# Four graph layers on one core: later evacuations and smaller cuts in the nucleus layer, the dot layer's weights folded there and its front taken tile by tile

## The diff under test

In the nucleus: the row maximum is negated in the reduction itself; the two bounds of the interval become two more columns of the threshold tables, and the copy of the goal is dropped. ScalarE takes its evacuations one pass (the first two transposed groups half a pass) later. The weights Wq and Wk are loaded into the place of U, folded by TensorE in round 0, scaled out by ScalarE, and stored in DRAM; M and Wv are loaded after the last R product. In the dot front the fold is gone, loads have a first chunk of one tile, and each engine goes tile by tile.

```diff
+            for k in range(KD + 1):
+                sp.wait_ge(fold_moved, k + 1)
+                sp.dma_start(fold_dram[k, :, :], xas[:, k % 2]).then_inc(fold_stored[k % 2], 16)
             load_u(0)
...
+                if g == 2 * T:
+                    sp.wait_ge(r_done, 2 * T)
+                    sp.dma_start(Wv[:, :, :], wv_dram).then_inc(next_in, 16)
+                    sp.dma_start(M[:, :, :], fold_dram[0:KD, :, :].rearrange("k p d -> p k d")).then_inc(next_in, 16)
...
+            def fold_biases():
+                pe.wait_ge(scaled, 2)
+                pe.wait_ge(fold_moved, KD)
...
                 if i + 3 < T:
                     logits(g + 3)
+                if g == 0:
+                    fold(2)
+                    fold(3)
+                    fold_biases()
...
             for g in range(3):
                 logits(g)
+            fold(0)
+            fold(1)
...
-                n = own.put(nc.vector.tensor_reduce(mx[u], lbank, AX.X, ALU.max))
-                own.wait(n)
-                nc.vector.tensor_scalar(nmax[u], mx[u], -1.0, None, ALU.mult).then_inc(nmax_ready, 1)
+                nc.vector.tensor_reduce(nmax[u], lbank, AX.X, ALU.max, negate=True).then_inc(nmax_ready, 1)
...
-                own.put(nc.vector.tensor_scalar(high, tables[u][:, PLUS, HALVINGS:], end * (1 + SLACK), None, ALU.mult))
-                own.put(nc.vector.tensor_copy(aim, goal[u]))
-                n = own.put(nc.vector.tensor_scalar(low, tables[u][:, PLUS, HALVINGS:], (1 - SLACK) / end, None, ALU.mult))
-                own.wait(n)
...
                     if n < len(passes):
-                        sums(*passes[n])
+                        ramps(*passes[n])
+                    if n == 6 and i >= 1:
+                        move_turned(g - 1, 0)
+                        move_turned(g - 1, 1)
+                    if n < len(passes):
+                        signs(*passes[n])
                     if n == 0 and i == 0:
                         exps(g + 2)
+                    if g == 0 and 2 <= n <= KD + 2:
+                        move_fold(n - 2)
                     if n == 1 and g == T:
                         move_post(END, 1)
-                    if n == 0 and i >= 2:
+                    if n == 1 and i >= 2:
                         move_xa(g - 2)
-                    if n == 1 and i >= BEHIND:
+                    if n == 2 and i >= BEHIND:
                         move_post(j, 0)
                         move_post(j, 1)
-                    if n == 3 and i >= BEHIND and g < T:
+                    if n == 4 and i >= BEHIND and g < T:
                         move_keys(j)
-                    if n in (5, 6) and i >= 1:
-                        for half in range(2):
-                            move_turned(g - 1, 2 * (n - 5) + half)
+                    if n == 6 and i >= 1:
+                        move_turned(g - 1, 2)
+                        move_turned(g - 1, 3)
...
+    QUERY = TC + 1
...
+            for t in range(T + 2):
+                if t < T:
+                    statistics(t)
+                if 0 <= t - 1 < T:
+                    output(t - 1)
+                if t < T:
+                    scale(t)
+                if 0 <= t - 1 < T:
+                    scale_of_output(t - 1)
+                if 0 <= t - 2 < T:
+                    move(t - 2)
...
             for t in range(T):
                 turn(t)
                 if t:
                     project(t - 1)
-                if t and t % TC == 0:
-                    queries(t // TC - 1)
+                if t >= QUERY:
+                    queries(t - QUERY)
             project(T - 1)
-            queries(QUARTERS - 1)
+            for n in range(T - QUERY, T):
+                queries(n)
```

More of the change, by code:

```diff
@@ L944, in nucleus_steps @@
     small = core.take(56, m.free)
[L945 to L952, removed]
+    nmax, Z, goal, got, f, s, r, y, d, rS = ([small[:, SLOTS * n + u:SLOTS * n + u + 1] for u in range(SLOTS)]
+                                             for n in range(10))
+    all_, left, S = (small[:, n:n + 1] for n in range(48, 51))
+    LOW, HIGH, COLS = HALVINGS + 1, HALVINGS + 2, HALVINGS + 3
     first, *tables = (core.take(3 * COLS).rearrange("p (k h) -> p k h", k=3) for _ in range(1 + SLOTS))
@@ L958, in nucleus_steps @@
     last_xaT = core.take(D).rearrange("p (k n) -> p k n", k=KD)
+    bq, bk, tb = (core.take(KD) for _ in range(3))
+    base = core.take(1)
+    Wq, Wk = U[:, 0], U[:, 1]
+    SCALE = 1.0 / float(D) ** 0.5
+    Wv, M = (core.take(KD * D, n * KD * D).rearrange("p (k d) -> p k d", k=KD) for n in (2, 3))
+    fold_in, scaled, fold_done, fold_moved, next_in = (sem(n) for n in (
+        "fold_loaded", "scaled", "folded", "fold_moved", "next_weights_loaded"))
+    fold_stored = [sem(f"fold_stored{u}") for u in range(2)]
     l_done, nmax_ready, e_ready, mid_ready, acc_ready = (sem(n) for n in ("logits", "minus_max", "exp", "mid", "s_sums"))
@@ L1109, in r_product, with fold @@
                     done.then_inc(r_done, 1)
+            def fold(k):
+                if k == 0:
+                    pe.wait_ge(fold_in, 64)
+                if k >= 2:
+                    pe.wait_ge(fold_moved, k - 1)
+                accumulate(nc, core.bank(4 + k % 2), [(Wq[:, o, k * P:(k + 1) * P], Wk[:, o]) for o in range(KD)]) \
+                    .then_inc(fold_done, 1)
+            def fold_biases():
+                pe.wait_ge(scaled, 2)
+                pe.wait_ge(fold_moved, KD)
+                accumulate(nc, core.bank(4), [(bk[:, o:o + 1].broadcast_to([P, P]), Wq[:, o]) for o in range(KD)])
+                for k in range(KD):
+                    accumulate(nc, core.bank(5)[:, k:k + 1], [(Wk[:, o, k * P:(k + 1) * P], bq[:, o:o + 1])
+                                                              for o in range(KD)])
+                accumulate(nc, core.bank(5)[:, KD:KD + 1], [(bq[:, o:o + 1].broadcast_to([P, P]), bk[:, o:o + 1])
+                                                           for o in range(KD)]).then_inc(fold_done, 1)
             def turn(g, groups):
                 pe.wait_ge(a_ready, g + 1)
+                if g == 0:
+                    pe.wait_ge(fold_moved, KD + 3)
                 if Begun.halves:
@@ L1272, in constants @@
                     value *= middle
-                    for h in range(COLS):
+                    for h in range(HALVINGS + 1):
                         n = own.put(nc.vector.memset(first[:, k, h:h + 1], value))
@@ L1276, in constants @@
                             value *= spread(h)
+                    end = ratio(HALVINGS - 1)
+                    for h, factor in ((LOW, (1 - SLACK) / end), (HIGH, end * (1 + SLACK))):
+                        n = own.put(nc.vector.memset(first[:, k, h:h + 1], value * factor))
                 own.wait(n)
@@ L1296, in halve @@
                 mid_at[g, h + 1] = mid.put(nc.vector.scalar_tensor_tensor(
-                    ahead, f[u].broadcast_to([P, HALVINGS - h]), 1 / ratio(h) / spread(h), ahead, ALU.add, ALU.mult))
+                    ahead, f[u].broadcast_to([P, COLS - 1 - h]), 1 / ratio(h) / spread(h), ahead, ALU.add, ALU.mult))
             def halve_by_sums(g, h):
@@ L1336, in find_cut @@
                 own.wait(last["c"])
-                last["d"] = own.put(nc.vector.scalar_tensor_tensor(B[:, :], C[:, 0:N], aim, B[:, :], ALU.is_ge, ALU.mult))
+                last["d"] = own.put(nc.vector.scalar_tensor_tensor(B[:, :], C[:, 0:N], goal[g % SLOTS], B[:, :],
+                                                                   ALU.is_ge, ALU.mult))
             def cut(g):
@@ L1372, in first_round @@
                     sum_y(END)
+                if g == 0 and k == 6:
+                    dve.wait_ge(fold_in, 64)
+                    nc.vector.tensor_scalar(bk[:, :], bk[:, :], SCALE, None, ALU.mult).then_inc(scaled, 1)
+                    nc.vector.tensor_scalar(bq[:, :], bq[:, :], 1.0, None, ALU.mult).then_inc(scaled, 1)
             def later_round(g, k):
@@ L1447, in move_xa @@
                 act.wait_ge(rs_ready, g + 1)
+                if g < 2:
+                    act.wait_ge(fold_stored[g], 16 * len(range(g, KD + 1, 2)))
                 if g >= 2:
@@ L1525, in _, with nucleus_out_and_dot_front @@
             post(T + END)
-def nucleus_out_and_dot_front(core, m, y_dram, x_dram, gamma_dram, beta_dram, weights, biases):
+    return Wv, M, tb, base
+def nucleus_out_and_dot_front(core, m, folded, y_dram, x_dram, gamma_dram, beta_dram, wrow_dram, bv_dram):
     nc = core.nc
     sem = lambda n: core.sem(f"df_{n}")
-    Wq, Wk, Wv, M = (core.take(KD * D, n * KD * D).rearrange("p (k d) -> p k d", k=KD) for n in range(4))
+    Wv, M, tb, base = folded
     hT = core.take(T * D, T * D).rearrange("p (k n) -> p k n", k=KD)
@@ L1543, in nucleus_out_and_dot_front @@
     bv = core.take(D, m.free)
-    crow, base = core.take(T), core.take(1)
-    bq, bk, tb = (core.take(KD) for _ in range(3))
+    crow = core.take(T)
```

(170 more changed lines are left out.)

98 lines of the change are left out of this document (26 added, 72 removed).

## The program it belongs to

```python
h = relu(layernorm(x))                       # before each layer
# layer 1, nucleus: two steps
logits = (Xa @ W1) @ W2 @ (Xa @ W3).T
A = softmax of the top-p part (p = 0.9) of each row of softmax(logits)
Xf = R @ Xf                                  # R: adjacency + I, rows scaled
Xa = A @ Xa
Z  = Z + (Xf @ U1[s] + Xa @ U2[s])
x  = x + layernorm(h + Z) * gamma + beta
# layer 2, dot attention
h = relu(layernorm(x))
q, k, v = h @ Wq.T + bq, h @ Wk.T + bk, h @ Wv.T + bv
z = q @ k.T / sqrt(512) * adj                # zeros become -10000
x = x + relu(softmax(z) @ v)
```

## Baseline

| what | value |
|---|---|
| time, median of three | 3631.74 us |
| the profiled execution: time / span | 3636.1 / 3634.3 us |
| step two of the nucleus, 1700 to 2200 us: TensorE / VectorE / ScalarE busy | 479.52 / 488.01 / 447.67 us |
| granted TensorE clock there | 1.00 |
| rounds there, by the scans counted | 12 |
| dot front: first load issued | 2357.30 us |
| dot front: 28 matmuls of 128x512 in one run of TensorE | 12.18 us |
| VectorE's operation on 128x512 in the dot front | 0.69 us |

### Profiler output for the unedited kernel

How to read it: one execution, slowest core, us unless ns; L and a number is a source line. 1 busy time by engine, 2 the same in 40 slices (tenths; PEclk the granted TensorE clock), 3 DMA queues, 4 the chain that set the end, 5 groups by cost and what they waited for, 6 DMA issues and landing times. The chain is left out here.

```text
span 3634.3 us, 40413 instructions
## 1 busy us (share of the span) xinstructions
PE 3217.2 (89%) x15000; PEld 1379.7 (38%) x15000; DVE 2665.1 (73%) x3768; ACT 2097.4 (58%) x2241; POOL 530.8 (15%) x274
## 2 busy tenths in 40 slices
PE   7799999785899998887999998869999997899978
PEld 3222222352444444433444444334444443222226
DVE  4699999669999999859999999262333334488854
ACT  2577777337888888438989986122111112477743
POOL 1266676230000000000000000020000000011100
PEclk9899999896899999988999999989999999999989
DMA  6110000220111112132111111130111105000011
GB/s 156 37 35 23 35 35 23 82 59 9 24 29 29 30 30 32 30 107 64 29 35 43 45 35 35 34 123 11 53 44 44 43 32 114 27 25 23 23 64 46
DMA packets 118915, 163.17 MB, mean 45 GB/s; under 512 B 38568, under 2 KB 72232, under 8 KB 113640
## 3 DMA queue, kind: packets, MB, share of 16 engines
q1 hardware_dynamic: 81152, 136.29, 11.0%
q0 software_dynamic: 37632, 25.17, 4.7%
HBM read 157.05 MB, written 29.56 MB: 51 GB/s over the span
## 5 line engine op out<-in xcount | busy, mean ns | idle before, releaser
L204 PE MATMUL banks<-arena 128*128 128x512 f32 (+5 forms) x3024 | 945.8, 466 | 76.6 <-DMA arena<-L_Wk 22.6
L1426 ACT ACTIVATE arena<-arena 128x2048 uint8<-128x2048 f32 x480 | 955.6, 1998 | 46.3 <-DVE arena L1306 38.0
L650 PE MATMUL banks<-arena 128*32 128x512 f32 x7168 | 812.3, 600 | 65.0 <-DVE arena L529 45.2
L204 PEld LDWEIGHTS banks<-arena 128*128 128x128 f32 (+3 forms) x3024 | 453.3, 174 | 520.3 <-issue 427.3
L1288 DVE SCALAR_TENSOR_TENSOR arena<-arena 128x2048 bf16<-128x2048 f32 x272 | 640.0, 2353 | 1.1
L1135 PE MATMUL banks<-arena 128*128 128x512 f32 x1024 | 471.4, 620 | 57.6 <-ACT arena L1441 57.6
L650 PEld LDWEIGHTS banks<-arena 128*32 128x32 f32 x7168 | 207.1, 110 | 635.6 <-issue 386.7
L394 ACT ACTIVATE banks<-arena 128x1024 f32<-128x1024 f32 x330 | 369.2, 1119 | 124.0 <-DVE arena L529 120.4
L1106 PE MATMUL banks<-arena 128*128 128x512 bf16 (+1 forms) x1280 | 420.1, 479 | 0.0
L529 DVE SCALAR_TENSOR_TENSOR arena<-banks,arena 128x1024 f32<-128x1024 f32 x330 | 388.1, 1218 | 12.9 <-PE banks L650 0.8
L520 DVE SCALAR_TENSOR_TENSOR arena<-arena 128x2048 f32<-128x2048 f32 x144 | 334.3, 2328 | 74.0 <-PE banks L650 52.7
(11 more groups left out here) (174 smaller groups left out, 2525.4 us busy)
## 6 DMA issues: line engine op xcount, KB each, us to landing
arena<-adjT POOLq DMA_DIRECT2D x48, 512.0 KB, 14.1
arena<-c SPq DMA_DIRECT2D x24, 1024.0 KB, 4.7
arena<-adjT SPq DMA_DIRECT2D x16, 1024.0 KB, 6.4
arena<-adj SPq DMA_DIRECT2D x16, 1024.0 KB, 5.0
arena<-x SPq DMA_DIRECT2D x12, 1024.0 KB, 13.6
x<-arena SPq DMA_DIRECT2D x32, 256.0 KB, 2.0
y<-arena SPq DMA_DIRECT2D x32, 256.0 KB, 2.4
arena<-L_U SPq DMA_DIRECT2D x4, 1024.0 KB, 8.5
```

What stands on the lines that cost most here:

```text
L204: last = nc.tensor.matmul(out, lhsT, rhs, start=(n == 0), stop=(n == len(pairs) - 1))
L650: last = nc.tensor.matmul(sums(par, b)[i * Q:(i + 1) * Q, :], Vs[:, par, jt, b * Q:(b + 1) * Q], tile_[:, i * BANK:(i + 1) * BANK], start= ...
L1426: nc.scalar.activation(out[g % 2][:, :], Es[u][:, :], func, bias=tables[u][:, MINUS, h:h + 1], accum_out=total[u]).then_inc(acc_ready, 1)
```

## Timing with the edit

New time over old: 0.9857, so faster.

The changed kernel takes 3579.62 us (median of four, 3578.56 to 3582.65), the kernel before 3632.01 us beside it: 0.9857 of the time, 95% interval 0.9844 to 0.9871, or 52.4 us less. The profiled execution has a span of 3577.2 us.

The account below looks back on a forecast made before the run. The prediction took TensorE, first late, as the dot front's limit, and VectorE as busy 488 of 500 us in step two. Savings of 36 + 7 + 14 less 7 lost made 50 us: 3582 us, range 3558 to 3606.

Parts of the forecast that it names:

- Step one: Nucleus, step one: evacuating one pass later frees about half of the waits, some 14 us saved in 14 rounds.
- VectorE's four dropped small operations: Nucleus, step two: VectorE loses four operations of about 0.15 us a block; 0.5 us net in 15 rounds, 7 us saved.
- The fold of the query and key weights in the first round: Nucleus, round one: the fold sits ahead of the first R product and waits for ScalarE's sixth pass; 7 us lost.
- The dot front: Dot layer's front: without the fold TensorE begins about 14 us after the first load; about 36 us saved.
- The way to slower: TensorE waits 2 us more in 28 rounds, first round loses 20 us, front gives only 35: 3673 us; slower 0.03.

## Looking back

### Why the prediction was right, and where its terms were off

**The main cause.** The largest part of the gain is ScalarE's order of evacuations: put alone into the kernel before it made it 29 us faster (3603.03 us). The front of the dot layer, 26.8 us shorter in the traces, is nearly as much, but was not run alone. In step one of the nucleus, TensorE waited 2.95 us in one piece for ScalarE's transposed groups before each product with A; the granted clock fell to a mean of 0.64 over the product's first 3.8 us, and its 32 matmuls took 15.70 us instead of 14.00. The product is a link of a ring (product, its evacuation, ScalarE's passes, the groups, next product), so rounds were about 44.6 us. Moving the first two groups by half a pass alone, with no work removed, cut the wait into 2.00 and 0.98 us; in seven of ten rounds the product took 14.00 us, most rounds 43.02 us, and the kernel 3612.83 us. With the whole order and the shorter VectorE work the rounds are 41.92 us, and VectorE is the limit.

**The total.** The forecast of 3582 us holds: 3579.62. But it held by luck, as terms with errors of up to 19 us cancelled.

- *Step one, forecast 14 us from ScalarE's later evacuations.* Right place, size off by more than a factor of two: from the first to the last scan of step one the whole change saves 32.7 us, and the order alone 27.3. The forecast took 1 us a round as the gain, half of VectorE's 2 us of waiting, and left the rest to TensorE's own work; that this work ran below full clock because of how its wait was cut is the missed step.
- *VectorE's four dropped small operations, forecast 0.5 us net a round, 7 us, in step two alone.* The length per round is right: 42.43 to 41.94 us in step two, which is 5.2 us shorter as a whole. The term left out that VectorE would become the limit of step one too. Putting the four back into the changed kernel costs 19 us, of which 6.4 lie in step one's rounds, 6.1 in step two's and 3.8 between the steps.
- *The fold of the query and key weights in the first round, forecast 7 us lost.* It lost 15.6 us up to the first scan. That it waits for ScalarE's pass and stands ahead of the product with R was seen; that ScalarE would then stand still twice (8.54 and 7.67 us) and hold VectorE's sums was not priced. With the folded biases behind the product with R the kernel takes 3566.80 us.
- *The dot front, forecast 36 us saved.* 26.8 us in the traces. The start (14.6 us after the first load, forecast about 14) and the later tiles (7.3 us) are as forecast; the first five tiles were put at 5.3 us each with some low clock, some 32 us in its sum, and took 39.2 us. VectorE waits 8.29 us there for the last load, and its operations with two inputs take up to 1.73 instead of 0.69 us while GpSimd works; taking the wait away alone changed the time by nothing that could be measured (3579.68 us).
- *The way to slower*, TensorE waiting 2 us more in 28 rounds for the transposed groups, did not come: between 950 and 1450 us these waits fell from 35.6 to 26.1 us. That ScalarE did the later evacuations in time in which it had stood still for the product before is the likely reason; no run separates it.

### What to carry to other kernels

Follow a round around the ring of engines and add its links; a wait inside the ring is paid once in its length and again if the clock falls behind it, so two short waits of TensorE can be cheaper than one of the same sum (here 1.7 us in most rounds). Work that is free on an idle engine is not free in its queue: put it behind what another engine waits for. And after each limit is lifted, price small operations again on the engine that is now the limit.

### What the hardware showed that was not expected

After one wait of 2.95 us TensorE's granted clock was 0.64 in the product's first 3.8 us; after two waits of 0.89 and 0.97 us it stayed at 1.00. After waits of 2.00 and 0.98 us, with six matmuls between them, it stayed at 1.00 in seven of ten rounds, and in three it fell behind the first wait. So rounds with the same wait did not all do the same, and one round of a trace is not enough to read the clock from. And VectorE's operations with two inputs of one element a partition, 0.16 us alone, took up to 1.12 us while GpSimd worked on tiles of 128x512; those with one input did not slow.
